# Eight steps of a recurrent scan in the loop body in place of sixteen

**Trace summary.** One profiled execution on the slowest core, in us unless ns is written; L12 is line 12 of the kernel. 1 busy time (PEld: TensorE's weight loads), 2 busy tenths in 40 slices (PEclk: granted clock), 3 DMA queues, 4 the chain that ended last, 5 costly groups with the idle time before them and its releaser, 6 DMA issues.

```text
span 2031.4 us, 102253 instructions
## 1 busy us (share of the span) xinstructions
PE 1856.9 (91%) x38986; PEld 1663.6 (82%) x38986; DVE 1637.8 (81%) x9579; ACT 738.8 (36%) x3618; POOL 870.8 (43%) x2278
## 2 busy tenths in 40 slices
PE   4999999998898999999999999899999999999988
PEld 3787888886797888888888888788888888888888
DVE  5877777776797888888888888878888888888887
ACT  1545454545233333333333333333333333333333
POOL 5666666661243333333333333333333333333333
PEclk8999999999999999999999999999999999999999
DMA  2111111110000000000000000000000000000000
GB/s 59 33 40 34 39 34 40 32 41 18 16 17 14 14 14 17 14 14 17 14 14 16 15 14 17 14 14 14 15 16 14 16 15 14 16 15 14 16 15 14
DMA packets 56238, 41.55 MB, mean 20 GB/s; under 512 B 3732, under 2 KB 53426, under 8 KB 55864
## 3 DMA queue, kind: packets, MB, share of 16 engines
q1 hardware_dynamic: 51768, 27.11, 4.6%
q0 software_dynamic: 4096, 8.46, 2.0%
HBM read 18.78 MB, written 16.78 MB: 18 GB/s over the span
## 4 chain that ended last, share of the span: by engine, by line
PE 61%; issue 9%; DVE 6%; ACT 1%; POOL 1%; DMA 0%; POOLq 0%; DVEq 0%
PE bank L744 61%; DVE u_b L651 3%; DVE u L648 2%; DVE u_a L647 2%; ACT c L453 1%; POOL rstd L349 0%; DMA emb<-table,ids_now 0%; POOL emb L311 0%; DVE xf L583 0%; PE bank L669 0%; ACT scan_x L406 0%; POOLq L55 0%; POOLq L179 0%; POOL scales L369 0%; POOL gwork L334 0%
## 5 line engine op out<-in xcount | busy, mean ns | idle before, releaser
L446 ACT ACTIVATE r<-bank 128x32 f32<-128x32 f32 x1024 | 153.0, 198 | 690.3 <-PE bank L744 690.3
L744 PE MATMUL bank<-scan_x,w_x 128*128 (+1 forms) x1548 | 372.9, 324 | 1.1 <-ACT scan_x L406 1.1
L381 POOL TENSOR_TENSOR rh<-r,h 128x32 f32<-128x32 f32 x512 | 134.4, 262 | 536.1 <-ACT r L446 536.1
L383 POOL TENSOR_TENSOR zh<-z,h 128x64 f32<-128x64 f32 x512 | 195.8, 383 | 369.4 <-ACT z L450 369.4
L744 PE MATMUL bank<-u_a,w_h 128*128 128x32 f16 x4096 | 211.4, 179 | 112.0 <-issue 111.7
L629 DVE TENSOR_TENSOR rh_a<-r,h 128x32 f16<-128x32 f32 x1024 | 181.5, 219 | 127.6 <-ACT r L446 120.8
L744 PEld LDWEIGHTS bank<-u_a,w_h 128*128 128x128 f16 x4096 | 167.2, 97 | 117.5 <-issue 114.6
L744 PEld LDWEIGHTS bank<-scan_x,w_x 128*128 128x128 f32 x1548 | 239.3, 195 | 1.8 <-ACT scan_x L406 1.5
L648 DVE TENSOR_TENSOR u<-c,omz 128x32 f32<-128x32 f32 x1024 | 240.0, 234 | 0.1
L744 PE MATMUL bank<-u_b,w_h 128*128 128x32 f16 x4096 | 207.9, 179 | 10.9
L448 ACT ACTIVATE one_less_z<-bank 128x64 f32<-128x64 f32 x512 | 115.0, 225 | 278.5 <-PE bank L744 278.5
(11 more groups left out here) (112 smaller groups left out, 4427.3 us busy)
## 6 DMA issues: line engine op xcount, KB each, us to landing
residual_scratch<-h SPq DMA_DIRECT2D x32, 256.0 KB, 2.4
res<-residual_scratch SPq DMA_DIRECT2D x128, 64.0 KB
out<-fin SPq DMA_DIRECT2D x128, 64.0 KB
emb<-table,ids_now POOLq DMA_INDIRECT x128, 2.8
w_h_in<-whT SPq DMA_DIRECT2D x1, 768.0 KB, 5.5
w_x<-wxT SPq DMA_DIRECT2D x1, 384.0 KB, 3.9
w_expert_in<-expert_wT SPq DMA_DIRECT2D x1, 320.0 KB, 3.0
const<-consts SPq DMA_DIRECT2D x1, 131.5 KB, 2.5
```

Of the source, the lines that this page charges most:

```text
L381: nc.gpsimd.tensor_tensor(rh[:, 0], r[:, 0], old[:, 0], ALU.mult).then_inc(g["rh"][0], 1)
L383: nc.gpsimd.tensor_tensor(zh[:], z[:], old, ALU.mult).then_inc(g["zh"], 1)
L446: nc.scalar.activation(r[:, m], pre_r[q][m][:, k:k + B], ACT.Sigmoid).then_inc(g["r"][m], 1)
L744: return mm(dst, w, x, start=first, stop=last, skip_group_check=True)
```

**Timings so far.**

| | before |
|---|---|
| time, median of 3 runs (range) | 2031.42 us (2030.15 to 2033.73) |
| span of the profiled execution | 2031.4 us |
| TensorE matmul (PE) busy | 1856.9 us, 91% |
| TensorE weight load (PEld) busy | 1663.6 us, 82% |
| VectorE busy | 1637.8 us, 81% |
| GpSimd busy | 870.8 us, 43% |
| ScalarE busy | 738.8 us, 36% |
| chain that ended last | PE 61%, "issue" 9%, VectorE 6% |
| queue q8, kind "instruction" | 356 packets, 5.83 MB |
| steps per iteration, unrolled pass + iterations | 16, 1 + 31 |

**Task.**

```python
xz = (einsum('btd,hd->bth', x, Wuz) + buz).transpose(1, 0, 2)    # xr, xc alike
def step(h, inp):
    xz_t, xr_t, xc_t = inp
    z = sigmoid(xz_t + h @ Wwz.T + bwz)
    r = sigmoid(xr_t + h @ Wwr.T + bwr)
    c = tanh(xc_t + h * r @ Ww.T + bw)
    h_new = z * h + (1.0 - z) * c
    return (h_new, h_new)
_, hs = jax.lax.scan(step, zeros((32, 256)), (xz, xr, xc))       # 512 steps
out = sigmoid(einsum('tbh,dh->btd', hs, Wo) + bo)
```

**Patch.**

`BODY`, the steps that one call of an engine's `scan` emits, stays at 8; `PACK`, the number of such calls in one loop iteration, goes from 2 to 1. The unrolled first pass then covers 8 steps in place of 16, and the loop behind it has 63 iterations of 8 steps in place of 31 of 16. What a step computes, in which order and on which engine, is the same.

```diff
 GS = 4
 GC = GS * B
 BODY = 2 * GS
-PACK = 2
+PACK = 1
```

**Predicted.** The prediction took TensorE to bound the scan, its waits at jumps back uncovered. 32 new jumps at 4.5 us add 144 us: 2031 + 144 = 2175 us, with a range of 2148 to 2192 us.

**Outcome.** Faster: a run takes 5.8% less time than it did.

The 8-step loop takes 1914.49 us, median of four runs (1914.01 to 1915.43), against 2032.58 us before in the same comparison: a ratio of 0.942, with a 95% interval of 0.940 to 0.943. It was forecast slower, and it is 118 us faster.

A forecast was written before the change was run, and what follows sets the result against it.

The forecast's parts named there:

- Where the gap lies, and that nothing hides it: At the end of a scan loop iteration TensorE waits 3.7 us for its own instructions; nothing hides the 32 new gaps.
- The number of jumps: In the scan's loop, 63 iterations of 8 steps give 62 jumps back in place of 30.
- The price of a jump: Each jump back in the scan costs 4.5 us, perhaps 3.7 to 5 us; 32 new ones add 144 us.
- The rival: TensorE's halved scan body stays in the instruction store, all gaps vanish: 2031 - 30 x 4.5 = 1896 us; chance of faster 0.07.

**Why the prediction was wrong.**

**The main cause.** TensorE's 8-step loop body, 558 matmuls and as many weight loads, stays in the engine's instruction store, and the 16-step body, 1116 and as many, doesn't. Before, each of the 30 jumps back made TensorE wait 3.7 us for instructions from memory, and with the slower matmuls behind the wait a jump cost 4.5 us; after, each of 62 jumps costs 0.26 us. The packets of the instruction queue show it, 356 before and 17 after. With TensorE's loop alone put back to 16 steps the kernel took 2042.45 us, beside 2037.02 for the kernel before, with all 356 packets; with the other four engines' loops at 16 steps and TensorE's at 8 it took 1910.35 us with 17.

**Where the gap lies, and that nothing hides it: right.** The prediction read the gap called "issue" as TensorE's wait for its own instructions at the end of an iteration. It was that, and the time followed it one for one: 30 x 4.5 us went, 62 x 0.26 us came, 119 us net against 118 measured.

**The number of jumps: right.** 62 were forecast in place of 30, and 62 gaps are in the trace after.

**The price of a jump: wrong, and this is the step that failed.** The prediction charged each of the 62 jumps the 4.5 us of the 30, which gave a time of 2175 us, and its range allowed only 3.7 to 5 us a jump. That price belongs to a body that has to be fetched again. Among such bodies it does hold: with 32 steps in the body and 14 jumps the gaps were 3.6 us each, and the kernel took 1958.53 us where that price gave 1959. At 8 steps the body is kept, a jump costs 0.26 us, and the price falls by a factor of 17. It isn't the number of steps or of iterations that decides: a 16-step body cut to 540 pairs showed 17 packets and no such gap, and an 8-step body lengthened to 1070 pairs showed 707 packets and 361 us of gaps. A body of the same split matmuls with 558 pairs showed none, so the split was not the reason.

**The rival: named, and priced too low in its chance.** The prediction put the case of a body that stays in the store at 1896 us with 0.07 for faster. Its time was off only by the price that it gave a kept jump, which was zero: 1896 + 62 x 0.26 = 1912 us, against 1914.49 measured. Its chance should have been far larger, from the trace before alone. The front's loop jumps back too. Its body of two sequences holds about 205 pairs of a matmul and a weight load, an estimate from the 2967 matmuls that the trace has between 60 and 480 us, in which the front gets through some 29 sequences. TensorE's matmuls have no "issue" gap there; all 30 are in the scan. First the busy time in that stretch (length, then PE, PEld, VectorE, ScalarE and GpSimd busy, us, with their instructions; granted clock, DMA share, GB/s), then the longest waits of TensorE in the kernel before (us in all, times, longest):

```profile
60.00:480.00 420.00, 420.00 (x2967) 341.36 (x2967) 329.40 (x1218) 216.00 (x377) 270.79 (x535) 1.00 0.15 36
```

```profile
PE bank L744 <- issue: 111.7, 30, 4.5
PE bank L669 <- DVE xm L550: 20.9, 2, 20.6
PE bank L669 <- DVE xf L583: 12.5, 2, 7.1
```

Line 744 is the scan's matmuls, line 669 the front's transposes. So a jump cost 4.5 us in one loop of this very program and nothing that shows in another, and the loop where it cost nothing was the shorter. A price read from one body could not be carried to half that body without asking on which side of that line it falls.

The Trainium skill, "Advanced Engine Details and Errata", section "ISA Cache", gives the store as 32 KB, 128 KB on TensorE, in lines of 16 KB that hold 256 instructions. An estimate from that page: 128 KB is 2048 instructions, so that the 16-step body (2232 and some for control) wouldn't fit and the 8-step body (1116 and some) would. The section also says "Only 2 cache lines!", which would be 512 instructions; the 8-step body was kept, so the runs contradict this for TensorE. With the 128 KB the runs agree on both sides of the change and in the line: 128 further pairs, which are 256 instructions, brought one more packet a jump (579, 643 and 707 packets at 62 jumps with 814, 942 and 1070 pairs), and 5.83 MB in 356 packets are 16.4 KB each. They differ on the bound: bodies of 814 and 942 pairs, 1628 and 1884 instructions, lie under 2048 and were fetched again all the same, and there the measurement decides.

**What to carry to other kernels.**

When a loop shows a gap at the end of each iteration that no engine releases, look at the instruction queue's packets for each jump: here nine or more packets a jump went with a body that was fetched anew, and none with one that was kept. When it is fetched anew, there are two ways out, fewer jumps (32 steps in the body, 1958.53 us) or a body short enough to stay (8 steps, 1914.49 us). With the same matmuls the price of a jump was 4.5 us at 16 and at 32 steps, 1116 and 2232 pairs of matmul and weight load, and 0.26 us at 558 pairs. Between 558 pairs, which were kept, and 814, which were fetched again, lies a line, and a price can't be carried across it. Engines have their own loops, and only the one with the long body needs the short loop: here TensorE at 8 steps with the others at 16 ran as fast as all at 8.

**What the runs showed of the hardware.**

The line between bodies that are kept and bodies that are fetched again lies above 558 pairs and below 814. A body that is fetched again brings 1.6 to 2.6 packets more for each jump than it holds at the measured 128 pairs a packet: 814 pairs are 6.4 packets, and 9.0 came; 1116 are 8.7, and 11.0 came; 2232 are 17.4, and 19.1 came. Instructions for control, which aren't counted among the pairs, are a part of it. One reading is that the engine fetches past the end of the loop before it jumps, and that the body and what is fetched past it must fit together; this was argued, not tried, and where between 558 and 814 pairs the line lies stays open.

The lengthened bodies of 8 steps showed two gaps for each jump, of some 3.1 to 3.4 and 2.4 to 2.6 us on average, and the unsplit ones a single one of 3.6 to 3.8. The second gap comes only 16 matmuls behind the first, as here with 1070 pairs (start us, us, engine, line, operation, tiles, times, idle before):

```profile
1004.47 0.59 PE L744 MATMUL bank<-u_a,w_h 128*128 128x16 f16 x16 [3.12 <-issue]
1007.72 0.59 PE L744 MATMUL bank<-zh_b,w_h 128*128 128x16 f16 x16 [2.66 <-issue]
```

Why these bodies have a second gap stays open.

With 32 steps in each engine's body a second instruction queue, q14, brought 124 packets in place of 13 to 18. It serves other engines than TensorE: it brought 13 packets with 8 steps in the other four engines' bodies and 18 with 16, whichever of the two TensorE's had. From 8 to 16 steps it grew by 5, so longer passes alone would bring it to some 28 at 32 steps (an estimate), far below 124. So at 32 steps some other engine's body was fetched again too, and no gap of TensorE came from it.

TensorE's granted clock fell to 0.50, the lower level, for nearly the whole scan in every kernel whose recurrent matmuls had been split to 16 columns, in one gate or more, or cut to about half in number. The engine was not idle for long there: in the two without gaps it was busy for 93 to 100% of the stretch from 1000 to 1100 us. In the 16-step kernel with about half the recurrent products that stretch reads (columns as in the row of 60 to 480 us above):

```profile
1000.00:1100.00 100.00, 93.48 (x1219) 83.29 (x1217) 88.81 (x577) 33.35 (x227) 39.46 (x118) 0.50 0.04 12
```

That kernel took 1949.63 us, more than the 1914.49 us of the 8-step kernel that does all the products.
